# A 32-row product of 512 columns cut into two passes of 256 columns, in a two-sided adjacency kernel

## The edit

`apply_rows4` goes through the eight 32-row blocks `k` twice. The first pass takes the columns of chunks 0 and 1 and waits for these two alone, the second takes those of chunks 2 and 3. A call has 256 columns where it had 512, and there are 128 calls a strip where there were 64. The weights `t_rep` are loaded again in the second pass. The wait for `tT_made` and the increments of `applied` and `rows4_final` move to the last block of the second pass.

```diff
                 def apply_rows4(i, b, begin=False, end=False, tT_strip=None):
-                    for g in range(ROWS4):
-                        pe.wait_ge(turned[b][g], (i + 1) * TURN)
-                    for k in range(KQ):
-                        if k == KQ - 1 and tT_strip is not None:
-                            pe.wait_ge(tT_made, tT_strip + 1)
-                        for a in range(QUADRANTS):
-                            for h in range(2):
-                                rows = at[a * Q:(a + 1) * Q, b, k, h, :, :].rearrange("p g n -> p (g n)")
-                                ins = t.matmul(acc[h * D:(h + 1) * D, a, :], t_rep[a * Q:(a + 1) * Q, k, :], rows,
-                                               start=(begin and k == 0), stop=(end and k == KQ - 1))
-                                if k == KQ - 1:
...
+                    for half in range(2):
+                        chunks = (2 * half, 2 * half + 1)
+                        for g in chunks:
+                            pe.wait_ge(turned[b][g], (i + 1) * TURN)
+                        for k in range(KQ):
+                            if half == 1 and k == KQ - 1 and tT_strip is not None:
+                                pe.wait_ge(tT_made, tT_strip + 1)
+                            for a in range(QUADRANTS):
+                                for h in range(2):
+                                    rows = at[a * Q:(a + 1) * Q, b, k, h, chunks[0]:chunks[1] + 1, :]
+                                    ins = t.matmul(acc[h * D:(h + 1) * D, a, half * W:(half + 1) * W],
+                                                   t_rep[a * Q:(a + 1) * Q, k, :], rows.rearrange("p g n -> p (g n)"),
+                                                   start=(begin and k == 0 and half == 0), stop=(end and k == KQ - 1),
+                                                   skip_group_check=True)
+                                    if k == KQ - 1 and half == 1:
...
```

More of the change, by code:

```diff
@@ L573, in apply_rows4 @@
                 def apply_rows4(i, b, begin=False, end=False, tT_strip=None):
-                    for g in range(ROWS4):
-                        pe.wait_ge(turned[b][g], (i + 1) * TURN)
-                    for k in range(KQ):
-                        if k == KQ - 1 and tT_strip is not None:
-                            pe.wait_ge(tT_made, tT_strip + 1)
-                        for a in range(QUADRANTS):
-                            for h in range(2):
-                                rows = at[a * Q:(a + 1) * Q, b, k, h, :, :].rearrange("p g n -> p (g n)")
-                                ins = t.matmul(acc[h * D:(h + 1) * D, a, :], t_rep[a * Q:(a + 1) * Q, k, :], rows,
-                                               start=(begin and k == 0), stop=(end and k == KQ - 1))
-                                if k == KQ - 1:
[L586 to L589, removed]
+                    for half in range(2):
[13 more added lines that the diff above has]
+                                    if k == KQ - 1 and half == 1:
+                                        if end:
+                                            ins.then_inc(rows4_final, 1)
+                                        else:
+                                            ins.then_inc(applied[b], TURN // (2 * QUADRANTS))
```

## What the kernel has to compute

```
h = max(layernorm(x), 0)
e = h + p * ((diag * h) @ W)          # users and items with their own p, diag, W
y = adj @ (adj.T @ e)
out = x + (layernorm(y) * gamma + beta + h)
```

## Where the time went without the edit

| what | value |
|---|---|
| median of three runs | 418.85 us |
| the profiled execution's own time | 416.86 us |
| its span in the profile | 415.0 us |
| PE (TensorE matmul) busy | 389.1 us, 94% |
| PEld (weight load) busy | 212.3 us, 51% |
| DVE (VectorE) busy | 282.7 us, 68% |
| the chain that ended last, by engine | PE 86%, DVE 7%, POOL 3% |
| the chain, by line | L557 41%, L583 34%, L595 8%, L570 3% |
| `apply_rows4` matmuls (L583) | 2560, 142.4 us busy, mean 590 ns, 0.0 us idle before them |

### One profiled run, no edit

The page is one execution under the profiler, slowest core; times in us unless marked ns, Lnnn a source line. Parts: engine busy times, 40 slices in busy tenths (PEclk is TensorE's granted clock), DMA queues, the critical chain, the costliest instruction groups (busy, mean ns, idle before and its releaser), DMA issues.

```text
span 415.0 us, 10923 instructions
## 1 busy us (share of the span) xinstructions
PE 389.1 (94%) x4634; PEld 212.3 (51%) x4634; DVE 282.7 (68%) x256; ACT 175.1 (42%) x350; POOL 151.0 (36%) x156
## 2 busy tenths in 40 slices
PE   6695999999999999999999999999999999999870
PEld 6573545546454554645455464545546464554350
DVE  5939977766677776657777665777766577777057
ACT  3353625527072542707254270725437072543240
POOL 2494451452350514325051432505143250505015
PEclk9897999999999999999999999999999999999996
DMA  6999999999998988989898898989899898000003
GB/s 201 353 349 344 348 347 348 348 348 338 285 323 261 305 267 282 307 279 315 266 305 260 285 303 279 317 271 306 253 286 306 278 321 270 5 0 0 0 2 126
DMA packets 106411, 107.80 MB, mean 260 GB/s; under 512 B 2720, under 2 KB 105120, under 8 KB 106400
## 3 DMA queue, kind: packets, MB, share of 16 engines
q1 hardware_dynamic: 106048, 107.62, 80.7%
q0 software_dynamic: 64, 0.00, 0.2%
q10 hardware_dynamic: 288, 0.02, 0.0%
HBM read 106.32 MB, written 1.31 MB: 259 GB/s over the span
## 4 chain that ended last, share of the span: by engine, by line
PE 86%; DVE 7%; POOL 3%; DMA 1%; issue 1%; ACT 0%; SPq 0%; DVEq 0%; ACTq 0%; POOLq 0%
PE t_ps L557 41%; PE acc L583 34%; PE acc L595 8%; PE turn L570 3%; POOL moved L261 1%; DMA resid<-in_x_dram 1%; POOL resid L274 1%; DVE a_in L502 1%; DVE at L421 1%; DVE a_in L505 1%; DVE at L409 1%; DVE var L493 1%; DVE at L414 1%; DVE at L408 0%; DVE a_in L511 0%
## 5 line engine op out<-in xcount | busy, mean ns | idle before, releaser
L449 DVE STREAM_TRANSPOSE at<-a_in 128x1024 f32<-128x1024 f32 x160 | 184.5, 1209 | 54.2 <-PE acc L583 27.6
L261 POOL TENSOR_TENSOR moved<-a_in,zero_sb 32x512 f32<-32x512 f32 x120 | 123.6, 1030 | 208.5 <-DMA a_in<-in_adj_dram 200.9
L557 PE MATMUL t_ps<-a_in,e_sb 128*64 128x256 f32 x1600 | 179.2, 383 | 0.0
L557 PEld LDWEIGHTS t_ps<-a_in,e_sb 128*64 128x64 f32 x1600 | 113.4, 138 | 57.2 <-issue 1.3
L583 PE MATMUL acc<-at,t_rep 32*64 32x512 f32 x2560 | 142.4, 590 | 0.0
L336 ACT COPY moved<-a_in 32x512 f32<-32x512 f32 x200 | 123.1, 616 | 4.9
L583 PEld LDWEIGHTS acc<-at,t_rep 32*64 32x64 f32 x2560 | 54.7, 132 | 86.4 <-issue 86.4
L346 ACT COPY t_rep<-turn 128x512 f32<-128x512 f32 x20 | 11.7, 586 | 176.9 <-PE turn L570 176.9
L462 DVE TENSOR_TENSOR tT_sb<-t_ps,tT_hi 64x1024 f32<-64x1024 f32 x20 | 24.3, 1215 | 47.9 <-ACT tT_hi L344 47.9
L454 DVE STREAM_TRANSPOSE at_last<-moved 128x2048 f32<-128x2048 f32 x20 | 45.2, 2261 | 0.0
L595 PE MATMUL acc<-at_last,t_sb 128*64 128x512 f32 x160 | 37.8, 593 | 1.7 <-ACT t_sb L350 1.7
(11 more groups left out here) (46 smaller groups left out, 86.6 us busy)
## 6 DMA issues: line engine op xcount, KB each, us to landing
a_in<-in_adj_dram SPq DMA_DIRECT2D x100, 1024.0 KB, 6.4
resid<-in_x_dram SPq DMA_DIRECT2D x5, 256.0 KB, 6.0
out_dram<-a_in SPq DMA_DIRECT2D x5, 256.0 KB, 2.0
at<-in_L_gnn_W_u_dram SPq DMA_DIRECT2D x2, 16.0 KB, 5.0
at<-in_L_gnn_W_i_dram SPq DMA_DIRECT2D x2, 16.0 KB, 4.2
gamma_sb<-in_L_gnn_ln_gamma_dram SPq DMA_DIRECT2D x1, 32.0 KB, 7.8
beta_sb<-in_L_gnn_ln_beta_dram SPq DMA_DIRECT2D x1, 32.0 KB, 6.3
at<-in_L_gnn_diag_u_dram ACTq DMA_DIRECT2D x1, 8.0 KB, 3.0
```

The costliest lines, as they stand in the source:

```text
L261: gp.tensor_tensor(dst, src, zero, ALU.subtract).then_inc(last_moved[b], 1)
L449: v.transpose(dst, src).then_inc(turned[b][g], TURN // 2)
L557: ins = t.matmul(t_ps[o:o + D, 0:W], e_sb[:, c * CHUNK + r, :], a_in[:, slot, r, :], start=(c == 0 and r < 2), stop=(c == CHUNKS - 1 and r ...
```

## Forecast, written ahead of the run

The prediction took TensorE to bound the kernel, with no chunk waiting to remove; twice the loads and matmuls would add 0.07 us a strip, 1.4 us over twenty strips, giving 420.3 us, range 417.5 to 429.

## Timing with the edit

Change in run time: +1.4%.

The changed kernel takes 424.48 us (median of 10 runs, 421.77 to 425.5) against 418.42 us (10 runs, 416.5 to 421.67). The ratio is 1.0137, with a 95% interval from 1.0103 to 1.0171: slower by 1.4%, some 5.7 us of 418.42 (the two medians lie 6.1 us apart). The profiled execution took 425.12 us, with a span of 423.2 us where that of before was 415.0 us.

The account below looks back on a forecast made before the run.

Parts of the forecast that it names:

- waiting for two chunks instead of four gives nothing: 32-row product: VectorE turns the last chunk about a strip before TensorE wants it, so the change removes no waiting.
- The sum for the steady part: 32-row product: 32 rounds of 0.217 us plus 0.18 us to fill, 7.12 us in place of 7.05.
- the 1.4 us forecast: All twenty strips: 0.07 us more a strip in the 32-row product, 1.4 us in all, giving 420.3 us.
- Its way to the slower side: 32-row product: loads and matmuls hold each round to 0.23 us, 0.49 us more a strip, kernel 428.6 us.
- the small term: 32-row product: twice the loads and matmuls for the same columns, 0.07 us a strip, 1.4 us in all.
- slower by over 1%: Whole kernel: chance 0.27, beside 0.70 for within 1% and 0.03 for faster by over 1%.

## Afterwards

### Why the prediction came near, and what it left out

**The main cause.** The changed kernel is 1.4% slower because TensorE runs short of instructions the first time through its code, in the first product ahead of the loop. In the profiled execution it stands still there for 2.03 us, and then loses nearly 7 us at half clock, which is 3.4 us of work. Of the 8.2 us between the two traces, 5.95 lie from the start of that product to the second turn of t behind it, and 0.7 in the seventeen strips behind; 1.5 lie ahead of the changed code and are not of the change. With two passes in that one product and one pass in all others the kernel took 424.06 us, where the kernel before, run beside it, took 417.65: all of the loss, within its interval. With 64 instructions put into the warm-up, the pause came exactly 64 instructions earlier in the product (after 151 matmuls, not 183). With the adjacency loads held back during that product, the pause was gone there (7.09 us in place of 10.64), and came back, as 1.42 and 2.45 us, in later products onto which the held loads had been pushed; the time, 425.27 us, stayed.

**What was removed.** The prediction said that waiting for two chunks instead of four gives nothing, because the transposes end a strip ahead. That was right: in neither trace does TensorE wait for a chunk in this product, and the only idle time in it after the change is the 2.03 us that no semaphore explains.

**The sum for the steady part.** Forecast were rounds (eight matmuls, one in each tile) of 0.217 us with hidden loads, a product of 7.12 us in place of 7.05 and 0.07 us more a strip. Measured were 0.04 us more (seventeen strips took 310.02 us in place of 309.34), so the burst of eight loads does hide behind 256 columns. Twenty such strips are about 0.8 us of the 5.7; the 1.4 us forecast were the whole of the loss that the prediction expected.

**The step that failed.** The forecast of 420.3 us took a product's rate in the steady part for its rate everywhere: "the product takes 32 rounds of 0.217 us [...] 0.07 us a strip and 1.4 us in all". This holds once the loop's code has been through. The first time, the instructions have to be fetched as well, and the change doubled them for the same work: 512 loads and matmuls in 7.2 us where there had been 256. The page of before had the row that bears on this, 8 instruction packets on their own queue beside loads that filled the DMA engines, and the prediction didn't use it. Its way to the slower side named a limit of issue for every round (0.23 us, 428.6 us, or more if it were sustained). That limit isn't there: the steady product took 7.16 us, where rounds of 0.23 us would have made it 7.54. What came was a gap of supply in one place. So the direction of the small term was foreseen and the main term was not: that 424.48 us lies inside the range of 417.5 to 429 is owed to an upper end put there for a limit that isn't there, and slower by over 1%, which came, had been given a chance of 0.27.

**The size.** A pause of 1.99 us put into the kernel before, with nothing else changed, cost 0.8%, some 3.4 us, with a stretch at half clock about half as long as in the profiled execution of the change. There the pause, the half clock and the steady part come to 2.03 + 3.4 + 0.8 = 6.2 us. But this execution is one of the two with the lowest granted clock of the ten (0.964; the others 0.971 to 0.983). The two with the highest, 0.980 and 0.983, took 422.74 and 421.77 us, and executions of the kernel before at 0.979 to 0.983, in later sessions, 416.86 to 417.83 us: 4 to 5 us are lost without a lower clock too, more than one pause of 2 us and 0.8 us explain. No trace shows such an execution. The nearest is the one with the 64 instructions more, where the clock stayed full behind the pause: the two strips there lost 5.0 us, by pauses of 2.10 and 1.06 us and by groups that ran slower at the full clock. So short supply seems to cost 4 to 6 us with or without a stretch at half clock; this is worked out from traces and granted clocks. No run had two passes everywhere and no pause, so that the whole 5.7 us hang on it isn't shown by a time.

### What to carry to other kernels

Cutting calls in two doubles the instructions for the same work, and they must be fetched the first time through the code: count the instructions in the straight code and the first round, look at the instruction queue's packets, and see whether the DMA engines are full at that time. The rate in the steady part, read from the trace, says nothing of this. A short pause of TensorE may bring a stretch at half clock with it, which in these runs cost between nothing and 3.4 us of work.

### What the runs showed of the hardware

- Instruction packets share the DMA engines with the data. With the engines full of loads (348 GB/s) until the packet came, 512 loads and matmuls in a row, at their first passage, brought pauses of 0.49 to 2.45 us; with the DMA share down to 0.15 the same code ran through in 7.16 us.
- With the engines as full, the product of the kernel before uses up 256 loads and matmuls in 7.1 us, and shows no pause. At 256 in 3.6 us it comes.
- The granted clock fell to its lower level within about 2 us of the end of pauses of 1.91, 1.99, 2.03 and 2.45 us; behind pauses of 0.49, 1.06, 1.42 and 2.10 us it did not. It stayed there about 3.4 us behind three of the four and nearly 7 us behind that of 2.03 us, in the changed kernel. What decides this was not tried.
